# Graph attention layer: who normalises x, sums h and copies the transposed blocks in the projection

**Profile.** The page is one execution under the profiler, slowest core; times in us unless marked ns, Lnnn a source line. Parts: engine busy times, 40 slices in busy tenths (PEclk is TensorE's granted clock), DMA queues, the critical chain, the costliest instruction groups (busy, mean ns, idle before and its releaser), DMA issues.

```text
span 1509.5 us, 30042 instructions
## 1 busy us (share of the span) xinstructions
PE 1461.0 (97%) x12750; PEld 1266.9 (84%) x12750; DVE 1439.9 (95%) x1300; ACT 1098.9 (73%) x970; POOL 617.7 (41%) x1109
## 2 busy tenths in 40 slices
PE   5796999999999999999999999999999999999998
PEld 4674888888888888888888888888888888888887
DVE  7989999999999999999999999999999999999993
ACT  3687888777776877777776877777776877767771
POOL 3766744444343544444433543444442543333000
PEclk9997999999999999999999999999999999999999
DMA  9617997789777886789767887779667887778000
GB/s 227 58 13 96 102 95 53 67 105 80 52 52 108 75 62 51 65 102 80 53 51 106 79 64 51 64 100 82 51 51 96 86 67 52 54 96 73 2 2 29
DMA packets 179431, 107.54 MB, mean 71 GB/s; under 512 B 19936, under 2 KB 176224, under 8 KB 179296
## 3 DMA queue, kind: packets, MB, share of 16 engines
q0 software_dynamic: 155904, 75.56, 66.3%
q1 hardware_dynamic: 23392, 30.05, 6.7%
HBM read 298.45 MB, written 8.42 MB: 203 GB/s over the span
## 4 chain that ended last, share of the span: by engine, by line
PE 93%; DVE 5%; DMA 1%; issue 1%; SPq 0%; ACT 0%; DVEq 0%; ACTq 0%
PE acc L790 90%; PE acc L752 2%; DVE xr L438 1%; DVE X L496 1%; DVE xr L476 1%; PE acc L743 0%; PE acc L794 0%; DMA work<-in_x 0%; DVE xr L462 0%; DVE xr L448 0%; DMA work<-q_rows 0%; DVE xr L463 0%; DVE xr L461 0%; DVE xr L486 0%; SPq L215 0%
## 5 line engine op out<-in xcount | busy, mean ns | idle before, releaser
L790 PE MATMUL acc<-X,work 128*128 128x257 f16 x12288 | 1368.5, 273 | 6.3 <-DVE work L663 6.3
L790 PEld LDWEIGHTS acc<-X,work 128*128 128x128 f16 x12288 | 1190.3, 97 | 178.5 <-DVE work L663 6.8
L284 POOL DMA_DIRECT2D adj_rows<-in_adj x1024 | 551.4, 551 | 716.9 <-DVE adj_cols L581 685.0
L378 ACT ACTIVATE work<-work 128x2048 f16<-128x2048 f32 x256 | 488.0, 1909 | 301.8 <-PE acc L790 286.7
L663 DVE SCALAR_TENSOR_TENSOR work<-work 128x2048 f16<-128x2048 f32 x256 | 584.8, 2285 | 27.5 <-ACT work L378 27.3
L656 DVE SCALAR_TENSOR_TENSOR work<-work,sigma,adj_cols 128x2048 f32<-128x2048 f32 x256 | 594.6, 2323 | 4.9 <-ACT work L363 1.4
L363 ACT ACTIVATE work<-work,r_j 128x1024 f32<-128x1024 f32 x256 | 278.5, 1135 | 22.0 <-DVE work L663 16.7
L363 ACT ACTIVATE work<-q_odd,r_j 128x1024 f32<-128x1024 f32 x256 | 278.3, 1134 | 16.8 <-DVE work L663 16.8
L581 DVE STREAM_TRANSPOSE adj_cols<-adj_rows 128x512 int32<-128x512 int32 x256 | 176.3, 699 | 0.0
L752 PE MATMUL acc<-q_odd,xr 128*128 128x258 f32 x256 | 77.4, 430 | 17.4 <-DVE xr L476 8.3
L752 PEld LDWEIGHTS acc<-q_odd,xr 128*128 128x128 f32 x256 | 49.6, 215 | 27.4 <-ACT xr L326 10.6
(11 more groups left out here) (78 smaller groups left out, 100.4 us busy)
## 6 DMA issues: line engine op xcount, KB each, us to landing
adj_rows<-in_adj POOLq DMA_DIRECT2D x1024, 64.0 KB, 3.9
xr<-in_x SPq DMA_DIRECT2D x16, 512.0 KB, 4.0
xr<-in_L_gnn_W_b POOLq DMA_DIRECT2D x16, 512.0 KB, 17.3
out<-xr SPq DMA_DIRECT2D x16, 512.0 KB, 4.1
work<-in_x SPq DMA_DIRECT2D x8, 512.0 KB, 20.7
work<-in_x SPq DMA_DIRECT2D x12, 256.0 KB, 8.3
work<-q_rows SPq DMA_DIRECT2D x4, 512.0 KB, 4.1
q_odd<-q_rows SPq DMA_DIRECT2D x4, 512.0 KB, 5.4
```

The lines of the kernel that those rows point to most:

```text
L284: pool.dma_start(rows8[QP * q:QP * (q + 1), n % R8], adj_v[s, m, k, q]).then_inc(s_rows[n % R8], 16)
L378: nc.scalar.mul(Et[:, at:at + 2, 0, :], Wt[:, i % RING], SCALE).then_inc(s_H, 1)
L790: return nc.tensor.matmul(acc[:, m, 0:F1], Et[:, 2 * (k % RING) + e, 1 if n == 2 else 0, m * P:(m + 1) * P], X16[:, 2 * k + e, 1 if n == 1 ...
```

**Old kernel.**

| what | us |
|---|---|
| time, median of 3 runs | 1510.94 |
| time of the profiled execution | 1511.28 |
| its span in the profile | 1509.5 |
| TensorE matmuls, busy | 1461.0 (97%) |
| VectorE, busy | 1439.9 (95%) |
| ScalarE, busy | 1098.9 (73%) |
| GpSimd, busy | 617.7 (41%) |
| last X low of the loop over pairs ends | about 115.3 |
| first matmul of the attention loop starts | about 135.6 |

**Task.**

```python
h = jnp.maximum(_layernorm(x, axis=-1), 0.0)      # eps 1e-5
Wh = h @ W_w + W_b
e = leaky_relu((Wh @ a1)[:, None] + (Wh @ a2)[None, :], negative_slope=0.2)
attention = softmax(jnp.where(adj > 0, e, -9e15), axis=1)
return x + attention @ Wh
```

**Modification.** ScalarE normalises only the first four blocks; the other 60 are normalised by GpSimd, without Relu and in place. The blocks are transposed by pairs, so that each feature half of a pair lies side by side in PSUM, and ScalarE copies both halves through Relu; the copy's accumulator gives the sums of h over the rows of the pair, so GpSimd no longer adds blocks and a matmul with ones for the sums goes. VectorE no longer copies odd blocks. The scale of X goes into the exponent of the column factors as a logarithm, by which VectorE's multiplication of the factors goes (the weights for s and t are multiplied by -0.2 for this, and later exponents are changed to match). The groups of statistics are 9 where they were 7, and their steps lie between the other operations of the pairs up to pair 23 (the last Newton steps in pairs 24 to 26). All 8 transposes of the first adjacency sets lie in the last 8 pairs, where 4 of them were, and the bias products lie ahead of these. The first adjacency transfers start behind block 4 instead of block 8, two after every three blocks, and the bias is loaded behind x.

```diff
-    GROUPS = [(0, 0, 1, 0), (0, 1, 2, 4), (0, 2, 4, 8), (1, 0, 2, Y), (1, 2, 4, Y + 8), (2, 0, 4, 2 * Y), (3, 0, 4, 3 * Y)]
-    STATS_AT = [None, None, (0, 2), (2, 2), (5, 2), (8, 4), (14, 4)]
+    GROUPS = [(0, 0, 1, 0), (0, 1, 2, 4)] + [(b // Y, b % Y // 4, b % Y // 4 + 2, b) for b in range(8, NB, 8)]
+    STATS_AT = [None, None, (0, 2), (2, 2)] + [(4 * g - 12, 4) for g in range(4, 9)]
+    STEPS = 12
...
-            def add_h(b):
-                pool.wait_ge(s_h, b + 1)
...
-                nc.gpsimd.tensor_tensor(h_sum[:, :], first, x_in[:, b, :], ALU.add).then_inc(s_hsum, 1)
+            def normalise(b):
+
+                pool.wait_ge(s_norm, GROUP[b] + 1)
+                nc.gpsimd.tensor_scalar(x_in[:, b, :], x_in[:, b, :], rstd[:, b:b + 1], shift[:, b:b + 1],
+                                        ALU.mult, ALU.add).then_inc(s_hp, 1)
...
-            for b in range(1, NB):
-                add_h(b)
-                if EARLY <= b < EARLY + NQ * SETS:
-                    load_quadrant(*divmod(b - EARLY, NQ))
+            for b in range(4, NB):
+                normalise(b)
+                turn, at = divmod(b - 4, 3)
+                if at < 2 and 2 * turn + at < NQ * SETS:
+                    load_quadrant(*divmod(2 * turn + at, NQ))
...
-            def copy_hT(b):
-
-                act.wait_ge(s_ht, b + 1)
-                if b >= 2:
-                    act.wait_ge(s_whp, b - 1)
-                nc.scalar.copy(hT[:, 0, :], ps_hT[0][:, 0:F]).then_inc(s_hT[0], 1)
+            def copy_hT(p):
+
+                act.wait_ge(s_ht, 2 * p + 2)
+                if p >= 2:
+                    act.wait_ge(s_whp, 2 * p - 2)
+                for c in range(KF):
+                    nc.scalar.activation(hT[:, p % 2, c, :], ps_hT[p % 2][:, 2 * c * P:2 * c * P + 2 * P], ACT.Relu,
+                                         accum_out=hs[:, c, p:p + 1]).then_inc(s_hT, 1)
...
-            normalise(0)
-            normalise(1)
+            for b in range(4):
+                normalise(b)
             copy_hT(0)
-            normalise(2)
             for p in range(PAIRS + 1):
                 if p >= 2:
                     x_high(2 * p - 4)
                     x_high(2 * p - 3)
-                if 2 * p + 3 < NB:
-                    normalise(2 * p + 3)
                 if p >= 1:
                     column_exps(p - 1)
-                if 2 * p + 2 < NB:
-                    copy_hT(2 * p + 2)
-                if 2 * p + 4 < NB:
-                    normalise(2 * p + 4)
+                if p + 1 < PAIRS:
+                    copy_hT(p + 1)
...
-                nc.vector.tensor_copy(hT[:, 1, :], ps_hT[1][:, 0:F]).then_inc(s_hT[1], 1)
...
-            def scale_columns(p):
-                dve.wait_ge(s_cexp, p + 1)
-                c = c_j[:, 2 * p:2 * p + 2]
-                nc.vector.tensor_scalar(c, c, sc[:, 8:9], 2.0, ALU.mult, ALU.mult).then_inc(s_c, 1)
...
             def pair(p):
 
-                copy_hT(2 * p + 1)
+                norms(p, 0)
                 if p >= 1:
                     read_s_t(p - 1)
-                norms(p, 0)
+                norms(p, 1)
                 if p >= 1:
                     greater_t(p - 1)
-                norms(p, 1)
+                norms(p, 2)
                 if p >= 2:
                     x_low(2 * p - 4)
-                norms(p, 2)
+                norms(p, 3)
                 if p >= 2:
                     x_low(2 * p - 3)
-                norms(p, 3)
-                if p >= 1:
-                    scale_columns(p - 1)
+                norms(p, 4)
...
-                if p >= PAIRS - TURNED:
-                    transpose(0, p - PAIRS + TURNED)
+                if p == PAIRS - SETS - 1:
+                    bias_s_t()
+                if p >= PAIRS - SETS:
+                    transpose(0, p - PAIRS + SETS)
...
-            for m in range(TURNED, SETS):
-                transpose(0, m)
...
+            for p in range(1, PAIRS):
+                if p + 1 < PAIRS:
+                    transpose_h(p + 1)
+                for b in (2 * p, 2 * p + 1):
+                    if b == 5:
+                        pe.wait_ge(s_sqr, 1)
+                    project(b)
```

More of the change, by code:

```diff
@@ L3 @@
 from contextlib import ExitStack
+from math import log
 F32 = mybir.dt.float32
@@ L17 @@
 SLOPE = 0.2
+GAIN = (1.0 - SLOPE) / SLOPE
 EPS = 1e-5
@@ L59, in gat_layer @@
     WH = 6
-    EARLY = 8
-    TURNED = 4
-    GROUPS = [(0, 0, 1, 0), (0, 1, 2, 4), (0, 2, 4, 8), (1, 0, 2, Y), (1, 2, 4, Y + 8), (2, 0, 4, 2 * Y), (3, 0, 4, 3 * Y)]
-    STATS_AT = [None, None, (0, 2), (2, 2), (5, 2), (8, 4), (14, 4)]
+    GROUPS = [(0, 0, 1, 0), (0, 1, 2, 4)] + [(b // Y, b % Y // 4, b % Y // 4 + 2, b) for b in range(8, NB, 8)]
+    STATS_AT = [None, None, (0, 2), (2, 2)] + [(4 * g - 12, 4) for g in range(4, 9)]
+    STEPS = 12
     XG = Y
@@ L109, in gat_layer @@
         scratch = xr[:, :, :, :].rearrange("p k m f -> p (k m f)")
-        hT = scratch[:, 0:512].rearrange("p (k f) -> p k f", k=2)
+        hT = cols8[:, 1].rearrange("p w i e -> p (w i e)").bitcast(F32)[:, 0:4 * F].rearrange("p (k c n) -> p k c n", k=2, c=KF)
+        hs = scratch[:, 0:KF * PAIRS].rearrange("p (c n) -> p c n", c=KF)
         ones = scratch[:, 512:640]
@@ L124, in gat_layer @@
         t_fac = scratch[:, 1984:2016]
-        h_sum = sb("h_sum", [P, F], F32)
+        h_sum = sb("h_sum", [P, KF], F32)
         mean_f = sb("mean_f", [P, F], F32)
@@ L144, in gat_layer @@
         ps_mean = acc[:, 1, :]
-        ps_hb = acc[:, 2, :]
         s_par = sem("params_loaded")
@@ L163, in gat_layer @@
         s_sqr = sem("squares_read")
+        s_lnx = sem("scale_of_x_ready")
         s_bound = sem("bound_ready")
@@ L169, in gat_layer @@
         s_ht = sem("h_transposed")
-        s_hT = [sem("hT_even_ready"), sem("hT_odd_ready")]
-        s_hsum = sem("h_summed")
+        s_hp = sem("h_by_gpsimd_ready")
+        s_hT = sem("hT_ready")
         s_whp = sem("wh_in_psum")
@@ L174, in gat_layer @@
         s_tt = sem("greater_t_ready")
+        s_root = sem("root_steps")
+        s_var = sem("variances_ready")
         s_cexp = sem("column_exps_ready")
-        s_c = sem("column_factors_ready")
         s_xhi = sem("x_hi_ready")
@@ L187, in gat_layer @@
         s_rf = sem("r_and_sigma_ready")
-        s_col = sem("h_sums_in_psum")
         s_hb = sem("mean_h_ready")
@@ L221, in _ @@
                 sp.dma_start(a_row[:, k, :], a[k * F:(k + 1) * F, :].rearrange("f o -> o f").broadcast_to([P, F])).then_inc(s_par, 16)
-            sp.dma_start(bias[:, 0:F], W_b.rearrange("(o f) -> o f", o=1).broadcast_to([P, F])).then_inc(s_bias, 16)
             for g in range(1, len(GROUPS)):
                 load_x(g)
+            sp.dma_start(bias[:, 0:F], W_b.rearrange("(o f) -> o f", o=1).broadcast_to([P, F])).then_inc(s_bias, 16)
             def load_q(s):
@@ L272, in _ @@
                                     pattern=[[-1, P]], channel_multiplier=1).then_inc(s_ident, 1)
-            def add_h(b):
-                pool.wait_ge(s_h, b + 1)
-                if b > 1:
-                    pool.wait_ge(s_hsum, b - 1)
-                first = x_in[:, 0, :] if b == 1 else h_sum[:, :]
-                nc.gpsimd.tensor_tensor(h_sum[:, :], first, x_in[:, b, :], ALU.add).then_inc(s_hsum, 1)
+            def normalise(b):
+                pool.wait_ge(s_norm, GROUP[b] + 1)
+                nc.gpsimd.tensor_scalar(x_in[:, b, :], x_in[:, b, :], rstd[:, b:b + 1], shift[:, b:b + 1],
+                                        ALU.mult, ALU.add).then_inc(s_hp, 1)
             def load_quadrant(n, q):
@@ L319, in normalise @@
                                      bias=shift[:, b:b + 1]).then_inc(s_h, 1)
-            def copy_hT(b):
-                act.wait_ge(s_ht, b + 1)
-                if b >= 2:
-                    act.wait_ge(s_whp, b - 1)
-                nc.scalar.copy(hT[:, 0, :], ps_hT[0][:, 0:F]).then_inc(s_hT[0], 1)
+            def copy_hT(p):
[5 more added lines that the diff above has]
+                                         accum_out=hs[:, c, p:p + 1]).then_inc(s_hT, 1)
             def column_exps(p):
                 act.wait_ge(s_tt, p + 1)
-                nc.scalar.activation(c_j[:, 2 * p:2 * p + 2], s_t[:, 2 * p:2 * p + 2, 1], ACT.Exp, scale=SLOPE,
+                nc.scalar.activation(c_j[:, 2 * p:2 * p + 2], s_t[:, 2 * p:2 * p + 2, 1], ACT.Exp, scale=-1.0,
                                      bias=t_top[:, p:p + 1]).then_inc(s_cexp, 1)
             def x_high(b):
-                act.wait_ge(s_c, b // 2 + 1)
+                act.wait_ge(s_cexp, b // 2 + 1)
                 nc.scalar.mul(X16[:, b, 0, 0:F], ps_wh[:, b % WH, 0:F], c_j[:, b:b + 1]).then_inc(s_xhi, 1)
-            normalise(0)
-            normalise(1)
+            for b in range(4):
+                normalise(b)
             copy_hT(0)
-            normalise(2)
             for p in range(PAIRS + 1):
@@ L380, in _ @@
             act.wait_ge(s_zt, 1)
```

(164 more changed lines are left out.)

**Outcome.** The edit saved 1.6% of the run time.

The changed kernel took 1486.69 us (median of 4 runs, 1486.29 to 1487.74), against 1510.72 us for the kernel before in the same comparison: ratio 0.9837, 95% interval 0.9824 to 0.9849, 24 us less. The profiled execution had 1486.66 us, with a span of 1484.9 us.

What follows compares the result with a forecast made beforehand. VectorE was taken to bound the projection while statistics run, TensorE the last pairs. About 11 us from an earlier projection end plus about 1 from the tail made 12 us less: 1499 us, between 1493 and 1508.

Steps and rivals of the forecast that it cites:

- VectorE is the limit while it makes statistics: In the projection before the attention loop: VectorE bounds while making statistics, busy 18.58 of 20 us against TensorE's 15.95.
- 22.6 us come off VectorE, about 8 are added: Projection: odd hT copies (13.3 us) and column scalings (9.3) leave VectorE; small statistics operations (5) and four transposes (about 3) come.
- Statistics are also spread, so less time is left in which TensorE alone sets the pace: Projection: statistics cover pairs 0 to 23 instead of the first 18, leaving less time at TensorE's pace; no separate size.
- The four transposes of the adjacency: Moved in from behind the attention loop: four transposes of 0.7 us each, adding about 3 us.
- About 2.6 us a pair while statistics run, the end near 104 us: VectorE needs 2.6 us a pair against TensorE's 2.16; projection ends near 104 us instead of 115.5, gaining about 11.
- ScalarE and GpSimd stay just below TensorE: Projection: ScalarE at about 2.1 us a pair, GpSimd under 2.1 (62 us in all), neither limiting.
- the feared 1.3 us: Rival: GpSimd normalisation takes 1.3 us instead of 0.73, projection ends near 118, kernel 1514 us; chance of slower overall 0.07.
- The bias products leave the tail, about 1 us: Behind the projection: the bias products leave the tail, gaining about 1 us.

**Why the prediction missed, point by point.**

The kernel became faster because work left VectorE, as forecast, and because the statistics were spread, which had been booked as a loss. It gained 24 us where 12 had been forecast, and its time of 1486.7 us lies under the range of 1493 to 1508 us.

**Main cause of the result.** VectorE set the pace over the first 18 of 32 pairs, at 3.66 us a pair, where TensorE by itself needs about 2.2. The change took work off VectorE and moved part of what stayed behind pair 18, where TensorE sets the pace and VectorE had room. These pairs then took 2.49 us each: 65.9 us became 44.9, which is 21 of the 24 us. With the scaling, half the copies of the transposed blocks and the crowded statistics put back on VectorE together, the kernel took 1508.5 us, 21.8 us of the gain gone again. Put back singly they cost 1.7, 8.2 and 8.1 us; together more than the sum. TensorE's clock is no rival of weight for these pairs: its mean was 0.90 before and 0.96 after, but it can have cost no more there than VectorE stood idle, 4.5 us before and 1.0 after, so at most 3.5 of the 21 us.

**"VectorE is the limit while it makes statistics": right.** It was busy 61.5 of 66.0 us in those pairs before, and 43.9 of 44.9 after.

**"22.6 us come off VectorE, about 8 are added": the difference was right, the terms were not.** VectorE's busy time over the 31 pairs fell from 86.2 to 71.3 us, by 14.9, where the terms give 14.6. Singly put back, the scaling with records of 7.5 us raised the busy time by 3.1, and the copies with records of 11.8 by 7.6. Records of neighbouring operations overlap, so that a line's busy time is an upper bound of what its removal frees. With the old order of the statistics put back, fewer small operations also gave no less busy time, 71.5 us against 71.3. The agreement of the difference is partly chance.

**"Statistics are also spread, so less time is left in which TensorE alone sets the pace": this is the step that failed.** It was booked against the change: the net 14.6 us off VectorE were turned into a gain of only 11. It was a gain of its own. VectorE's work before was 61.5 us in the first 18 pairs and 24.7 in the last 13, where TensorE filled 28.8 of 29.5 us. After it was 43.9 and 27.4: 17.6 us less where VectorE sets the pace, and 2.7 us more where it costs nothing. With the old order alone put back the kernel took 1494.8 us, 8.1 more. From the first reading of s and t to the last it then took 82.4 us, against 95.4 before and 73.7 in the changed kernel: the work that left gave 13.1 us, much as its amount says, and the spreading 8.7 more. The four transposes of the adjacency that moved into the last pairs, booked at 3 us, lie in that room too: the last 13 pairs took 28.8 us against 29.5 before.

**"About 2.6 us a pair while statistics run, the end near 104 us": too high, and the end does not follow from the pace.** At 2.6 us for 24 pairs and 2.16 for the last seven, s and t of the last pair would be read 77.5 us after the first, at 98 us if the first stays at 20.6, where it was 116 before. That is a gain of about 18 us and not 11; no row shows how 104 comes about, or the 2.6. From pair 3 to pair 25 the changed kernel took 2.35 us a pair (27.77 to 79.43 us). The prediction priced operations by their records and left VectorE's idle time as it was; the idle time in the first 18 pairs fell from 4.5 to 1.0 us as well.

**Not foreseen: the first pair.** Its s and t are read 2.7 us earlier (17.84 against 20.56 us). In the kernel before, the first odd copy stood behind the second group of statistics in VectorE's queue, and TensorE waited 3.4 us for it at 17 us:

```profile
16.93 2.09 PE L752 MATMUL acc<-q_odd,xr 128*128 128x258 f32 x4 [3.40 <-DVE xr L476]
```

This cause is read from the trace; no run tried it alone.

**"ScalarE and GpSimd stay just below TensorE": right that they stay below, with more room than forecast.** Over the 31 pairs ScalarE was busy 1.7 us a pair and GpSimd 1.5, where about 2.1 had been put for each. GpSimd took 0.56 us a block, so the feared 1.3 us did not come. The Trainium skill, page "GPSIMD Engine Reference", section 3.1 (Elementwise), puts a two-input operation at about 2.6 cycles an element and a simple loop at best at 1.8; the trace agrees in direction, 0.56 us for one input against 0.73 us for two. That normalising had to leave ScalarE is shown as well: with it back there, ScalarE was busy 20.00 of 20 us, at 2.62 us a pair, and the kernel took 1494.3 us.

**"The bias products leave the tail, about 1 us": right in kind.** The first store of q follows the last read of s and t after 4.42 us instead of 4.97, so about 0.6 us.

**What to carry to other kernels.**

Where two engines take turns at setting the pace, count each engine's work stretch by stretch: work moved from the stretch where its engine is the limit to one where another engine is costs nothing, and that can be worth as much as removing it. Relieve the engine first, then spread; spreading alone gave 3 us here, and 8 us beside the relief. Price an operation that is added or removed by the distance from start to start, not by its record, and take an engine's busy time from the window and not from a sum of lines.

**What the runs showed of the hardware.**

Operations overlap in their records on VectorE and ScalarE. In the changed kernel a copy of 256 columns out of PSUM with its accumulator read takes about 0.36 us from start to start, though the two records add up to 0.56. The timeline of ScalarE there (start, duration, engine, line, operation):

```profile
57.00 0.37 ACT L329 ACTIVATE adj_cols<-acc 128x256 f32<-128x256 f32 x1
...
57.26 0.19 ACT L329 ACTIVATION_READ_ACCUMULATOR adj_cols<-acc 128x1 f32 x1
...
57.35 0.37 ACT L329 ACTIVATE adj_cols<-acc 128x256 f32<-128x256 f32 x1
...
57.62 0.20 ACT L329 ACTIVATION_READ_ACCUMULATOR adj_cols<-acc 128x1 f32 x1
57.71 0.84 ACT L339 ACTIVATE X<-acc,c_j 128x256 f16<-128x256 f32 x2
```

The accumulator read starts before its copy has ended, and the next copy 0.09 us behind it. A copy without a sum, in the kernel before, is followed by the next operation after 0.25 us (22.38 to 22.63 us), so by estimate a sum comes at about 0.1 us, not at the 0.19 us of its record. On VectorE the overlap shows in the busy time: 32 copies put back, with records of 11.8 us, raised it by 7.6 us. The Trainium skill, page "Perfetto Trace Analysis", section Optimizing Scalar/DVE Operations, says that a profiled latency holds a part that overlaps with the next instruction; the trace agrees.

The crowded statistics cost TensorE more than their gaps. In the kernel before, a pair that held all twelve Newton steps left TensorE waiting twice (1.73 and 1.31 us), and behind that it ran for some 3 us at a granted clock of 0.50, its level of 1.2 GHz. The windows of the kernel before around one such place (stretch, length, busy us and instructions of TensorE, its weight loads, VectorE, ScalarE and GpSimd, then TensorE's clock, DMA share, GB/s), and TensorE's projection matmuls behind the two waits and at a clock of 1.00:

```profile
60.00:66.00 6.00, 3.40 (x18) 2.49 (x16) 5.55 (x35) 2.33 (x7) 3.72 (x6) 1.00 0.63 42
66.00:69.00 3.00, 2.56 (x7) 2.08 (x8) 2.07 (x8) 2.91 (x8) 1.49 (x3) 0.50 0.18 14
...
63.80 1.11 PE L752 MATMUL acc<-q_odd,xr 128*128 128x258 f32 x4 [1.73 <-DVE X L496]
66.44 2.09 PE L752 MATMUL acc<-q_odd,xr 128*128 128x258 f32 x4 [1.31 <-DVE xr L476]
...
109.05 1.04 PE L752 MATMUL acc<-q_odd,xr 128*128 128x258 f32 x4
```

The four projection matmuls at 66.44 us took 2.09 us, where four take 1.04 us at a clock of 1.00 (109.05 us); the same shows at 49 and 86 us. In the changed kernel the clock falls to 0.50 at 26 to 28 us and is 1.00 in each of the 20 us windows from 30 to 90 us. How much of the order's 8.1 us is this clock was not tried apart, but one place shows a part of it. With the old order put back, TensorE waited 2.76 us for GpSimd's normalising, which waited for the crowded Newton steps, and then ran at 0.50 from 25 to 31 us. Eight projection matmuls took 3.65 us there, where eight took 2.01 us at 1.00 (at 20.3 us in the same run), and VectorE waited 3.5 us for the last of them. By these figures about 1.6 of the 8.1 us are the clock, an estimate; the rest was not divided further.
